# Attention and 2-D filtering of 64 channels: one attend group of eight heads, Q and K projected and split early, stacks issued half a step ahead

### Which function is being tuned?

```python
q = (msa @ Wq + bq).reshape(B, N, L, H, Hd)      # k and v likewise
scores = jnp.einsum('bnihd,bnjhd->bnhij', q, k) / jnp.sqrt(jnp.float32(Hd))
scores = scores + pb[:, None]
attn = jax.nn.softmax(scores, axis=-1)
attn_out = jnp.einsum('bnhij,bnjhd->bnihd', attn, v).reshape(B, N, L, D)
attn_out = attn_out @ Wo + bo
x = msa + attn_out
...
k = jnp.einsum('ijk,imk->ijmk', hx, hy)[0]       # layers 1 to 3, k moved to channels first
k_f = jnp.fft.rfft2(k, s=(fft_size, fft_size)) / fft_size
u_f = jnp.fft.rfft2(x.astype(jnp.float32), s=(fft_size, fft_size))
y = jnp.fft.irfft2(u_f * k_f, s=(fft_size, fft_size))[..., :L, :L]
out = y + x * bias[:, None, None]
```

### What was edited?

The two attend calls of four heads become one of eight, with one signal. TensorE's step now starts with half of a convolution, then projects Q and K of channel n, runs scores 4 to 7 of channel n - 1 and all of its transposes, and ends with scores 0 to 3 of channel n around the attend of n - 1. On DVE the splits of Q and K stand near one another. On the SyncE queue the first three stack groups follow one another (with one filter load between) and the fourth stands at the head of the next step. POOL's split of XT is in two parts. Each engine's loop gets its own numbers of steps ahead and behind. The diff (blank lines and long removed runs left out; the removed code is that of the functions shown above):

```diff
--- before.py
+++ after.py
@@ -167,14 +167,18 @@
             return not isinstance(channel, int) or 0 <= channel < N
-        def over_channels(eng, step):
-            for n in range(3):
+        def begins(channel, first):
+            return exists(channel) and not (isinstance(channel, int) and channel < first)
+        def over_channels(eng, step, ahead, behind):
+            for n in range(-ahead, behind + 1):
                 step(n)
-            with eng.Fori(3, N - 2) as n:
+            with eng.Fori(behind + 1, N - ahead) as n:
                 step(n)
-            for n in range(N - 2, N + 2):
+            for n in range(N - ahead, N + behind):
                 step(n)
         def wait(eng, s, value):
@@ -309,44 +313,50 @@
             for layer in range(LAYERS):
                 load_toeplitz(sp, 0, layer)
+            def next_xt(n):
+                sp.wait_ge(xts_ready, 2 * n)
+                load_xt(n)
+            def next_toeplitz(m, layer):
+                sp.wait_ge(c_done, 6 * (m - 1) + (2 * layer + 2))
+                load_toeplitz(sp, m, layer)
+            def next_x(n):
+                sp.wait_ge(res_done, n)
+                load_x(n)
+            def next_stack(n, c):
+                stack(sp, n, c)
+            def store(m):
+                if not exists(m):
+                    return
+                sp.wait_ge(x_ready, 3 * m + 3)
+                sp.dma_start(out[bass.ds(m, 1), :, :].rearrange("a (b p) d -> p (a b) d", p=P),
+                             OUT[:, :, :]).then_inc(out_stored, 16)
             def step(n):
...
+                if begins(n, 1):
+                    next_stack(n, 3)
+                if begins(n + 2, 2):
+                    next_xt(n + 2)
+                if begins(n - 1, 1):
+                    next_x(n - 1)
+                if begins(n - 2, 1):
+                    next_toeplitz(n - 2, 2)
+                store(n - 3)
+                if begins(n - 1, 1):
+                    next_toeplitz(n - 1, 0)
+                if begins(n + 1, 1):
+                    next_stack(n + 1, 0)
+                if begins(n + 1, 1):
+                    next_stack(n + 1, 1)
+                if begins(n - 1, 1):
+                    next_toeplitz(n - 1, 1)
+                if begins(n + 1, 1):
+                    next_stack(n + 1, 2)
+            over_channels(sp, step, 2, 3)
             sp.wait_ge(out_stored, 16 * N)
@@ -427,22 +437,20 @@
                                                    PR[:, h, b, j * P:(j + 1) * P], ident_sb[:, :])
                 last.then_inc(t_done, 1)
...
+            def attend(n):
+                if not exists(n):
+                    return
+                pe.wait_ge(pt_even, 4 * n + 4)
+                pe.wait_ge(pt_odd, 4 * n + 4)
+                pe.wait_ge(v_ready, n + 1)
+                wait(pe, res_done, n)
+                for q in range(Q):
+                    for j in range(B):
+                        for c in range(4):
+                            h = 4 * q + c
+                            last = nc.tensor.matmul(A_bank[1][32 * c:32 * c + 32, q * L:(q + 1) * L],
+                                                    V[:, j, HD * h:HD * (h + 1)], PT[:, h, j, :],
+                                                    start=(j == 0), stop=(j == B - 1))
                 last.then_inc(av_done, 1)
             def project_out(n):
@@ -480,9 +488,9 @@
                         wait(pe, u_low, 3 * m)
                     else:
                         pe.wait_ge(x_ready, 3 * m + layer)
-                    if layer < 2:
-                        last_q = 2 * m + 6 + 2 * layer
+                    if layer == 1:
+                        last_q = 2 * m + 8
                         pe.wait_ge(q_ready, min(last_q, 2 * N) if isinstance(m, int) else last_q)
                     toeplitz_product(C_bank[0], X if layer else X1, TP[:, layer, 0, :], c_done)
                 else:
@@ -500,39 +508,38 @@
             pe.wait_ge(pb_copied, 2 * (L // PAIR_ROWS))
             def step(n):
-                early = isinstance(n, int) and n == 0
-                scores(n, 0)
-                if not early:
+                conv(n - 3, 0, 1)
+                if begins(n, 2):
+                    next_q(n)
+                scores(n - 1, 4)
+                if begins(n, 1):
+                    next_k(n)
+                transposes(n - 1, 0)
+                scores(n - 1, 5)
+                conv(n - 3, 1, 0)
+                transposes(n - 1, 1)
+                project_out(n - 2)
+                scores(n - 1, 6)
+                transposes(n - 1, 2)
+                conv(n - 3, 1, 1)
+                scores(n - 1, 7)
+                transposes(n - 1, 3)
+                transposes(n - 1, 4)
+                conv(n - 3, 2, 0)
+                transposes(n - 1, 5)
+                if begins(n, 1):
                     values(n)
                 transposes(n - 1, 6)
-                scores(n, 1)
+                conv(n - 3, 2, 1)
                 transposes(n - 1, 7)
                 conv(n - 2, 0, 0)
+                scores(n, 0)
+                scores(n, 1)
+                attend(n - 1)
                 scores(n, 2)
-                attend(n - 1, 1)
                 scores(n, 3)
...
+            over_channels(pe, step, 0, 3)
         @block.scalar
@@ -606,7 +613,7 @@
                 if not exists(n):
                     return
                 act.wait_ge(v_done, n + 1)
-                wait(act, av_done, 2 * n)
+                wait(act, av_done, n)
                 nc.scalar.copy(V[:, :, :], A_bank[0][:, :]).then_inc(v_ready, 1)
             def copy_pt(n, h):
@@ -619,7 +626,7 @@
                 if not exists(n):
                     return
-                act.wait_ge(av_done, 2 * n + (q + 1))
+                act.wait_ge(av_done, n + 1)
                 nc.scalar.activation(AO[:, 0, q, :], A_bank[1][:, q * L:(q + 1) * L], ACT.Identity,
                                      bias=bcol_sb[:, 2, q:q + 1]).then_inc(ao_high, 1)
@@ -631,32 +638,32 @@
                 nc.scalar.copy(U[:, :], C_bank[0][:, L:2 * L]).then_inc(u_ready, 1)
             def step(n):
+                exps(n - 1, 1)
+                copy_ao(n - 2, 0)
+                copy_v(n - 1)
+                copy_ao(n - 2, 1)
+                exps(n - 1, 2)
+                if begins(n, 1):
+                    copy_q(n)
+                exps(n - 1, 3)
+                if begins(n, 1):
+                    copy_k(n)
+                copy_pt(n - 1, 0)
+                copy_u(n - 3, 1)
+                exps(n - 1, 4)
+                exps(n - 1, 5)
+                copy_pt(n - 1, 2)
+                exps(n - 1, 6)
+                copy_pt(n - 1, 3)
+                exps(n - 1, 7)
+                copy_pt(n - 1, 4)
+                copy_u(n - 3, 2)
+                copy_pt(n - 1, 5)
                 copy_pt(n - 1, 6)
                 copy_u(n - 2, 0)
                 exps(n, 0)
...
+            over_channels(act, step, 0, 3)
         @block.vector
@@ -778,7 +785,7 @@
                 if not exists(n):
                     return
-                dve.wait_ge(ao_high, 2 * n + (q + 1))
+                dve.wait_ge(ao_high, 2 * n + 2)
                 nc.vector.scalar_tensor_tensor(AO[:, 1, q, :], A_bank[1][:, q * L:(q + 1) * L],
                                                bcol_sb[:, 2, q:q + 1], AO[:, 0, q, :].bitcast(fp32),
                                                ALU.add, ALU.subtract).then_inc(ao_low, 1)
@@ -824,42 +831,46 @@
                                                    ALU.mult, ALU.add).then_inc(x1_ready, 1)
             def step(n):
...
+                attention_low(n, 0)
+                attention_low(n, 1)
+                inverse(n + 1, 2)
+                maxima(n + 1, 4)
+                if begins(n + 2, 1):
+                    split_high(n + 2, 0, q_ready)
+                if begins(n + 2, 1):
+                    split_low(n + 2, 0)
+                if begins(n + 2, 1):
+                    split_high(n + 2, 1, k_ready)
+                inverse(n + 1, 3)
+                if begins(n + 2, 1):
+                    split_low(n + 2, 1)
+                maxima(n + 1, 5)
+                image_low(n - 1, 1)
+                copy_pt(n + 1, 1)
+                inverse(n + 1, 4)
+                maxima(n + 1, 6)
+                residual(n)
+                inverse(n + 1, 5)
+                image(n - 1, 1)
+                maxima(n + 1, 7)
+                statistics(n)
+                inverse(n + 1, 6)
+                centre(n)
+                inverse(n + 1, 7)
+                image_low(n - 1, 2)
+                normalised(n)
+                copy_pt(n + 1, 7)
+                image(n - 1, 2)
+                maxima(n + 2, 0)
+                maxima(n + 2, 1)
+                image_low(n, 0)
+                inverse(n + 2, 0)
+                maxima(n + 2, 2)
+                maxima(n + 2, 3)
+                image(n, 0)
+                inverse(n + 2, 1)
```

(46 more changed lines are left out.)

### Where does the old version spend its time?

How to read it: one execution, slowest core, us unless ns; L and a number is a source line. 1 busy time by engine, 2 the same in 40 slices (tenths; PEclk the granted TensorE clock), 3 DMA queues, 4 the chain that set the end, 5 groups by cost and what they waited for, 6 DMA issues and landing times.

```text
span 1613.4 us, 46210 instructions
## 1 busy us (share of the span) xinstructions
PE 1432.4 (89%) x11952; PEld 1244.2 (77%) x11952; DVE 1182.7 (73%) x4129; ACT 1024.7 (64%) x3303; POOL 1049.4 (65%) x1733
## 2 busy tenths in 40 slices
PE   4645899999999998999999999999999999999986
PEld 1204788888888888888888888888888888888875
DVE  4204787778777887778777887778777887778774
ACT  1216667666666667666766667666766667666762
POOL 0003777677766776677777776677767777677763
PEclk8857999999999999999999999999999999999999
DMA  9797667776678777877777777877788777877773
GB/s 366 297 351 158 147 142 161 170 168 159 146 164 182 159 146 155 178 160 151 159 168 171 160 150 161 176 163 151 158 167 172 160 150 161 176 162 148 159 158 59
DMA packets 187239, 276.14 MB, mean 171 GB/s; under 512 B 24144, under 2 KB 126416, under 8 KB 185168
## 3 DMA queue, kind: packets, MB, share of 16 engines
q1 hardware_dynamic: 184672, 272.13, 74.4%
q10 hardware_dynamic: 2544, 3.74, 0.8%
HBM read 122.09 MB, written 19.46 MB: 88 GB/s over the span
## 4 chain that ended last, share of the span: by engine, by line
DMA 30%; SPq 27%; DVE 15%; PE 14%; issue 11%; DVEq 1%; ACT 1%; ACTq 0%; POOL 0%; POOLq 0%
DMA STACK<-QKS 25%; SPq L238 24%; DMA pair_sb<-in_pairT 5%; DVE QKS L719 5%; PE S_bank L402 3%; DVE PR L759 2%; SPq L245 2%; PE C_bank L206 2%; DVE QKS L712 2%; DVE PT L774 2%; PE T_bank L426 1%; PE C_bank L196 1%; DVE neg_max L759 1%; PE C_bank L227 1%; PE A_bank L227 1%
## 5 line engine op out<-in xcount | busy, mean ns | idle before, releaser
L903 POOL TENSOR_SCALAR PR<-PR,inv_sum 128x256 f32<-128x256 f32 x1024 | 545.1, 544 | 445.7 <-DVE inv_sum L768 443.2
L602 ACT ACTIVATE PR<-PR,neg_max 128x256 f32<-128x256 f32 x1024 | 513.3, 514 | 7.1 <-DVE neg_max L759 6.8
L759 DVE CUSTOM_DVE_ANT_0 PR<-S_bank,PB 128x256 f32<-128x256 f32 x1024 | 386.3, 417 | 115.3 <-DMA PB<-pb_dram 65.2
L616 ACT COPY PT<-T_bank 128x512 f32<-128x512 f32 x384 | 227.6, 593 | 168.9 <-PE T_bank L426 168.8
L402 PE MATMUL S_bank<-STACK 128*128 128x256 f32 x1024 | 236.6, 313 | 99.3 <-DMA STACK<-QKS 88.3
L426 PE MATMUL T_bank<-ident_sb,PR 128*128 128x128 f32 x2048 | 312.0, 275 | 5.2 <-POOL PR L903 5.2
L402 PEld LDWEIGHTS S_bank<-STACK 128*128 128x128 f32 x1024 | 156.0, 191 | 151.5 <-issue 105.2
L206 PE MATMUL C_bank<-TYS,US 128*128 128x256 f32 x1152 | 264.1, 318 | 3.7 <-ACT U L631 3.7
L426 PEld LDWEIGHTS T_bank<-ident_sb,PR 128*128 128x128 f32 x2048 | 234.4, 140 | 33.3 <-POOL PR L903 30.5
L196 PE MATMUL C_bank<-TP,X 128*128 128x256 f32 x768 | 232.9, 385 | 5.0 <-issue 4.1
L630 ACT CAST US<-C_bank 128x256 fp32r<-128x256 f32 x192 | 71.6, 373 | 255.8 <-PE C_bank L198 255.8
(11 more groups left out here) (64 smaller groups left out, 2381.6 us busy)
## 6 DMA issues: line engine op xcount, KB each, us to landing
STACK<-QKS SPq DMA_DIRECT2D x1016, 128.0 KB, 4.1
TP<-filters_dram SPq DMA_DIRECT2D x192, 256.0 KB, 4.9
pair_sb<-in_pairT SPq DMA_DIRECT2D x16, 2048.0 KB, 10.1
XT<-in_xT SPq DMA_DIRECT2D x64, 256.0 KB, 5.1
XR<-in_x SPq DMA_DIRECT2D x64, 256.0 KB, 4.6
out<-OUT SPq DMA_DIRECT2D x64, 256.0 KB, 4.6
pb_dram<-pb_stage ACTq DMA_DIRECT2D x64, 32.0 KB
W<-in_w SPq DMA_DIRECT2D x4, 256.0 KB, 12.7
```

Of the source, the lines that this page charges most:

```text
L602: nc.scalar.activation(PR[:, h, b, :], PR[:, h, b, :], ACT.Exp, bias=neg_max[:, h, b:b + 1], scale=-1.0, accum_out=row_sum[:, h, b:b + 1]) ...
L616: nc.scalar.copy(PT[:, h, :, :], T_bank[h % 2][:, :]).then_inc((pt_even, pt_odd)[h % 2], 1)
L759: nc.vector.tensor_tensor_reduce(out=PR[:, h, b, :], in0=S_bank[h % 2][:, b * L:(b + 1) * L], in1=PB[:, h, b, :], scale=-1.0, scalar=3.0e3 ...
L903: nc.gpsimd.tensor_scalar(PR[:, h, b, :], PR[:, h, b, :], inv_sum[:, h, b:b + 1], 1.0, ALU.mult, ALU.mult).then_inc(norm_done, 1)
```

### How long did it take before?

| before | value |
|---|---|
| time, median of 3 runs | 1621.39 us |
| time of the profiled execution | 1615.15 us |
| its span | 1613.4 us |
| TensorE matmul (PE) busy | 1432.4 us, 89% |
| VectorE (DVE) busy | 1182.7 us, 73% |
| ScalarE (ACT) busy | 1024.7 us, 64% |
| GpSimd (POOL) busy | 1049.4 us, 65% |
| chain that ended last: DMA and SyncE queue | 30% and 27% of the span |
| stretch 200 to 1400 us: granted TensorE clock | 1.00 |

### What happened to the run time?

New time over old: 0.913, so faster.

The changed kernel takes 1484.9 us (median of 4 runs, 1482.78 to 1486.93) against 1624.54 us before in the same comparison. The ratio is 0.913, with a 95% interval of 0.909 to 0.918.

What follows compares the result with a forecast made beforehand. The prediction took a loop around the single QKS buffer to set the 22.6 us channel period. From 1621 us it took 80 us of TensorE stack wait and gave back 27 us: 1568 us, range 1525 to 1620.

Steps and rivals of the forecast that it cites:

- the direction: Whole kernel: faster by over 0.5% at chance 0.76, within 0.5% at 0.08, slower by over 0.5% at 0.16.
- a loop around the single QKS buffer: Next Q cast waits for the last stack's landing; sets the 22.57 us period, estimated at 18 to 19 us after, not binding.
- The cap: TensorE's stack wait goes, saving at most 1.3 us in each of about 62 channels, 80 us.
- new tight places: TensorE: transpose 7 follows scores 7 without attend and project_out between; with transposes' dependence on POOL, costs 27 us.
- The feared chain: Scores 7 through normalise to transpose 7, plus waiting for PT: 1.8 us a channel against 1.3 saved, about 1650 us; slower 0.16.
- Filling and draining: Start and end of the kernel's pipeline: claimed to keep their length.

### Why was the prediction wrong, though it had the direction?

The forecast was 1568 us, with a range of 1525 to 1620; measured were 1484.9 us.

**The main cause.** Before, each channel's scores waited for the chain from the split of K on VectorE, over the issue of eight stack transfers and a filter load on SyncE, to their landing: 10.0 us, with too little TensorE work to cover it. With the stack transfers after the first channel left out and the old order kept, the kernel took 1489.2 us (before 1614.5 us in the same comparison) and TensorE was busy for 600.00 of 600 us. The full change took 1484.9 us (before 1624.5 us). In the stretch of 800 to 1400 us a channel takes 22.63 us before, 20.81 us without the transfers and 20.76 us after the change. So waiting for that chain cost all that the change gained there. The new order splits K some 12.8 us before scores 2, and the wait is gone. Which of the moves on the five engines are needed for this is open: no run put the order of a single engine back in the new kernel.

**Which branch of the chain.** The prediction said that a loop around the single QKS buffer (the next split waits for the last of sixteen transfers) set the 22.57 us. The loop and the forward path (from K's split to the scores) have the same period by necessity, so the agreement of 22.57 us with the period proved nothing. With the input load and the output store, 1.3 us of issue, taken out of that loop alone the kernel took 1622.7 us (1.004 of before): VectorE's 25.9 us of waiting for QKS vanished, TensorE's 70.1 us of waiting for stacks became 71.5 us. With K's split alone moved forward on VectorE, which shortens both, the kernel took 1591.7 us (0.985) and TensorE's wait fell to 20.2 us, while VectorE's stayed (27.0 us). So the loop by itself did not set the time, and the forward path was at least as tight. Its sum comes to the period as well: 12.6 us of work of TensorE and VectorE from scores 2 at 902.93 us to the end of K's split at 915.51 us, and 10.0 us to the next scores 2. By how much it was the tighter one is not shown: in the trace of before VectorE works without a gap from the release of QKS at 908.84 us to the end of K's split, and no run shortened the forward path alone. That the direction came out right in spite of the wrong step owes something to luck: the change relaxes both.

**The size, which put the time outside the range.** This is the step that failed. The prediction capped the gain at TensorE's idle time, 600 - 565.68 us in 600, 1.3 us a channel, 80 us in all; even with nothing given back that makes 1541 us. Measured was 22.63 - 20.76 = 1.87 us a channel in the same stretch (2.05 us from 200 to 800 us), and 2.06 us from the first store to the last with the ends included, 130 us in all. The cap was false because the busy time of matmuls is not fixed work. The same 182 matmuls of a channel fill 565.68 / 600 x 22.63 = 21.34 us before and 595.79 / 600 x 20.76 = 20.61 us after: of the 1.87 us, 1.15 us were idle and 0.72 us counted as busy. With the old order and the stack transfers left out they filled 20.81 us, so it is the waits and not the order that account for most of it.

The rows suggest how. Busy time is the union of records that each last some 0.28 us, although back-to-back ones start 0.12 us apart (twelve matmuls of a projection take 1.57 us together). At a wait the last record's tail has nothing on top of it, and the first pair of score matmuls behind it takes 0.50 us where other pairs take 0.40 to 0.48 us. The scores' group shrank from 36.6 us (160 instructions) to 31.1 us (158), attend, part of which follows the wait, from 21.4 to 19.3 us (320 each). No run isolates this, so it remains a reading.

The weight loads tell more: PEld was busy 508.09 us of 600 before, 19.2 us a channel, and 550.02 of 600 after, 19.0 us a channel, so here the work is the same. It was idle 3.47 us a channel before and 1.73 us after, a difference near the gain. But 3.47 us would have been too high a cap, as half of it stays in the kernel after; without the stack transfers, with no matmul waiting at all, 1.80 us stay.

The Trainium skill has a page "Perfetto Trace Analysis" whose section "Identifying the Most-Contended Engine" says that matmul busy share is not a good measure of how close TensorE is to its limit, and advises the share of weight loads, beside the share of peak arithmetic. This case's traces agree: matmuls stood at 94% of the stretch before and there was still over 8% to be had, while weight loads stood at 85%, and at 92% after.

**What was given back.** The prediction gave back a third of the gain, 27 us, to new tight places, transpose 7 above all. Almost nothing was: between 200 and 1400 us of the trace after, weight loads wait 0.4 us a channel for maxima before a score, as they did before, and 0.4 us ahead of a convolution, of which the matmuls show 0.15 us as idle, some 9 us in the whole run. TensorE waits neither for POOL nor for a stack. The feared chain (scores 7 to transpose 7) did not bind.

**Merging attend.** Alone in the old order it made the kernel slower, 1691.0 us (1.046): attend left the stretch where TensorE waits for the stacks and entered the one after it, and between 200 and 1400 us the trace shows 1.8 us of stack waits and 0.7 us of POOL wait a channel, against 1.3 us and nothing before. In the new order nothing waits there. Whether the new order would be as fast with two groups was not tried.

**Filling and draining** were said to keep their length. Filling did (first store at 193.0 and 193.9 us). The last three channels took 52.4 us from store to store before and 43.1 us after, so draining became a little shorter, by more than the 5.6 us that three channels gain in the steady stretch.

### What carries over to other kernels?

Measure TensorE's headroom with a run that leaves the suspected transfer out. The idle time of matmuls showed 1.3 us of the 1.9 us that were there, the idle time of weight loads 3.5 us, of which 1.8 us stayed in the run in which no matmul waited; the truth lay between. When two waits in one pipeline have the same period, the period does not tell which binds: shorten one branch alone and see whether the time falls, since here a wait vanished and the time did not. Place a long transfer chain by how much work of the bound engine lies between its source and its first use, and before moving other loads behind it ask who stands waiting for them.

### What did the runs show of the hardware that was not expected?

The issue of one stack transfer of 128 KB holds the SyncE queue for about 0.6 us (8 in 5.24 us), so sixteen of them fill over 10 us of a channel's 20.8 us. A single one lands 3.3 us after its issue (median of the kernel after, 800 to 1005 us), 4.1 us in the kernel before: for a group of stacks the issue counts as much as the flight.

In the run with sixteen stacks in a row, a gap of TensorE was followed by a lower clock. Busy times by stretch of that run:

```profile
901.00:907.00 6.00, 6.00 (x57) 5.18 (x56) 3.91 (x18) 4.60 (x17) 1.54 (x2) 1.00 0.87 180
907.40:912.00 4.60, 0.00 (x0) 0.00 (x0) 2.09 (x8) 1.65 (x6) 1.38 (x4) 0.74 0.99 245
912.00:916.20 4.20, 4.13 (x16) 3.86 (x17) 0.77 (x2) 0.59 (x1) 3.19 (x7) 0.50 0.23 77
916.80:926.00 9.20, 9.20 (x85) 8.34 (x85) 8.23 (x29) 7.82 (x27) 6.52 (x13) 1.00 0.25 54
```

After 4.60 us with no matmul the granted clock was 0.50, the 1.2 GHz level, for the next 4.2 us, and four transposes took 1.11 us where they take 0.60 us at 1.00. The wait thus cost more than its own length. In the kernel before, waits of up to 2.5 us left the granted clock of the steady stretch at 1.00.
